# Scan stage of a recurrent layer: contraction in two halves over two steps, gating and projection one step later

## The diff under test

The contraction of a tile is issued in two halves of two state groups each, the first in the tile's last step, the second in the first step of the next tile, behind the projection of the tile two before. The gating moves from the second step of the next tile to its third, and turn and direct term with it. The projection moves to the first step of the tile after that. ScalarE's two copies move from behind the exponentials to the end of a step, one step later for the turn and two for the projection. The counting of the readers of N follows.

```diff
--- before.py
+++ after.py
@@ -866,13 +866,13 @@
             return min(t // STEPS + 1, NC)
 
         def norm_at(t):
-            return t // STEPS + max(t - 2, 0) // 4 + max(t - 3, 0) // 4
+            return t // STEPS + max(t - 3, 0) // 4 + max(t - 5, 0) // 4
 
         def turn_at(j):
-            return 2 * j + norms_until(4 * j + 5)
+            return 2 * j + norms_until(4 * j + 6)
 
         def project_at(j):
-            return 2 * j + 1 + norms_until(4 * j + 6)
+            return 2 * j + 1 + norms_until(4 * j + 8)
 
         block = ctx.enter_context(nc.Block())
 
@@ -992,17 +992,18 @@
                     pe.matmul(Y[:, 0:DI], xc[:, j % RING, c], d_diag[:, c], start=(c == 0), stop=False,
                               skip_group_check=True)
 
-            def contract(j):
+            def contract(j, half):
                 s = j % RING
-                pe.wait_ge(v_ok.sem, v_ok.at(4 * j + 3, 4))
-                if norms_until(4 * j + 3):
+                if half == 0:
+                    pe.wait_ge(v_ok.sem, v_ok.at(4 * j + 3, 4))
                     pe.wait_ge(c_ok.sem, c_ok.at(norms_until(4 * j + 3) - 1))
-                for n in range(4):
+                for n in range(2 * half, 2 * half + 2):
                     for q in range(4):
                         mm = pe.matmul(Y[q * B:(q + 1) * B, 0:DI], cd[:, s, q, n * B:(n + 1) * B],
                                        h[:, (4 * j + q) % HR, n * DI:(n + 1) * DI], start=False, stop=(n == 3),
                                        skip_group_check=True)
-                mm.then_inc(y_ok.sem, 1)
+                if half:
+                    mm.then_inc(y_ok.sem, 1)
 
             drive(0)
             drive(1)
@@ -1012,14 +1013,19 @@
                     drive(t + 2)
                 if t % STEPS == 0:
                     norm(t)
-                if t % 4 == 1:
-                    if j:
-                        turn(j - 1)
+                if t % 4 == 0 and j:
+                    if j > 1:
+                        project(j - 2)
+                    contract(j - 1, 1)
+                if t == 0:
+                    direct(0)
+                if t % 4 == 2 and j:
+                    turn(j - 1)
                     direct(j)
-                if t % 4 == 2 and j:
-                    project(j - 1)
                 if t % 4 == 3:
-                    contract(j)
+                    contract(j, 0)
+            project(NTILE - 2)
+            contract(NTILE - 1, 1)
             turn(NTILE - 1)
             project(NTILE - 1)
 
@@ -1077,16 +1083,17 @@
                 if t + 1 < L:
                     decay_exp(t + 1, 0)
                     decay_exp(t + 1, 1)
-                if t % 4 == 2 and j:
-                    turned(j - 1)
-                if t % 4 == 3 and j:
-                    projected(j - 1)
                 if t % STEPS == 0:
                     norm(t)
                 if t + 2 < L:
                     decay_tanh(t + 2)
                 if t % STEPS == 0:
                     scale_c(t)
+                if t % 4 == 3 and j:
+                    turned(j - 1)
+                if t % 4 == 1 and j > 1:
+                    projected(j - 2)
+            projected(NTILE - 2)
             turned(NTILE - 1)
             projected(NTILE - 1)
 
@@ -1132,7 +1139,7 @@
             for t in range(L):
                 decayed(t, 0)
                 decayed(t, 1)
-                if t % 4 == 1 and t > 4:
+                if t % 4 == 2 and t > 4:
                     gated(t // 4 - 1)
                 driven(t, 0)
                 driven(t, 1)
```

## What the kernel has to compute

```python
def step(h, inp):
    dA_t, dB_t, x_t, C_t, t = inp
    h = h * dA_t + dB_t * x_t[:, :, None]
    nrm = jnp.sqrt(jnp.sum(h * h, axis=(1, 2), keepdims=True))
    fac = jnp.minimum(20.0 / (nrm + 1e-08), 1.0)
    h = jnp.where(t % 10 == 0, h * fac, h)
    y = jnp.einsum('bdn,bn->bd', h, C_t) + D_param * x_t
    return (h, y)
...
x_ssm = jnp.swapaxes(ys, 0, 1)
x_out = x_ssm * (gate * jax.nn.sigmoid(gate)) @ W_out.T
scale = jax.nn.sigmoid(residual_scale) * 0.5
return x + scale * x_out
```

## The kernel as it stood

| | |
|---|---|
| median of 3 runs | 2201.38 us (2190.58 to 2217.7) |
| profiled execution, its own time | 2202.66 us |
| span of its trace | 2200.9 us |
| TensorE matmul busy | 1750.0 us (80%) |
| VectorE busy | 1411.3 us (64%) |
| ScalarE busy | 1093.5 us (50%) |
| GpSimd busy | 774.2 us (35%) |
| mean granted TensorE clock, as a share of its full speed | 0.842 |

### Its profile

How to read it: one execution, slowest core, us unless ns; L and a number is a source line. 1 busy time by engine, 2 the same in 40 slices (tenths; PEclk the granted TensorE clock), 3 DMA queues, 4 the chain that set the end, 5 groups by cost and what they waited for, 6 DMA issues and landing times. The chain is left out here.

```text
span 2200.9 us, 33024 instructions
## 1 busy us (share of the span) xinstructions
PE 1750.0 (80%) x10712; PEld 1018.4 (46%) x10712; DVE 1411.3 (64%) x2905; ACT 1093.5 (50%) x1773; POOL 774.2 (35%) x500
## 2 busy tenths in 40 slices
PE   4778888787787878777888889888888866777766
PEld 2334434434433444434555555555555444666653
DVE  3544554545545454436888777978778865788776
ACT  2222333322322232227778777878777854455543
POOL 1000000000000000007787768767776754333310
PEclk9898999889889898996789676968777877899888
DMA  4122222222222222217555444545445523111002
GB/s 155 67 85 74 91 72 91 87 81 87 91 91 80 82 81 81 78 64 152 138 133 150 120 125 117 149 120 150 120 128 141 135 75 97 57 57 51 26 2 77
DMA packets 257319, 212.28 MB, mean 96 GB/s; under 512 B 21440, under 2 KB 243648, under 8 KB 257184
## 3 DMA queue, kind: packets, MB, share of 16 engines
q1 hardware_dynamic: 257184, 210.69, 32.9%
HBM read 126.72 MB, written 83.89 MB: 96 GB/s over the span
## 5 line engine op out<-in xcount | busy, mean ns | idle before, releaser
L933 POOL TENSOR_TENSOR s_z<-s_a,s_dtb 128x1024 f32<-128x1024 f32 x256 | 595.5, 2363 | 9.2 <-DMA s_dtb<-dt 9.2
L958 PE MATMUL s_U<-s_dtx,s_bd 32*128 32x256 f32 x2048 | 355.7, 474 | 118.9 <-DVE s_h L1120 51.3
L1105 DVE TENSOR_TENSOR s_a<-s_h,s_dA 128x512 f32<-128x512 f32 x512 | 326.8, 678 | 33.4 <-ACT s_dA L1045 33.4
L1045 ACT ACTIVATE s_dA<-s_z 128x512 f32<-128x512 f32 x512 | 287.4, 594 | 90.0 <-DVE s_a L1105 83.5
L623 DVE TENSOR_TENSOR m_hid<-m_hb,m_pc 128x512 f32<-128x512 f32 x128 | 88.0, 687 | 380.7 <-PE m_pc L332 313.1
L958 PEld LDWEIGHTS s_U<-s_dtx,s_bd 32*128 32x128 f32 x2048 | 213.6, 222 | 242.7 <-issue 85.7
L1120 DVE TENSOR_TENSOR s_h<-s_a,s_U 128x512 f32<-128x512 f32 x460 | 293.4, 678 | 1.9 <-PE s_U L958 1.9
L304 POOL TENSOR_SCALAR m_pt<-m_mv 128x4 f32<-128x4 f32 x16 | 3.7, 230 | 779.6 <-DVE m_mv L635 779.6
L1037 ACT ACTIVATE s_z<-s_z 128x1024 f32<-128x1024 f32 x256 | 267.1, 1043 | 5.9 <-POOL s_z L933 5.9
L323 PE MATMUL m_gu<-m_xnT,m_gate_w 128*128 128x512 f32 x288 | 177.6, 702 | 86.1 <-DVE m_bcd L658 51.8
L510 ACT ACTIVATE m_sl<-m_gu 128x512 f32<-128x512 f32 x144 | 85.5, 594 | 229.2 <-PE m_gu L324 229.0
(11 more groups left out here) (187 smaller groups left out, 2596.4 us busy)
## 6 DMA issues: line engine op xcount, KB each, us to landing
bcd<-m_bcd SPq DMA_DIRECT2D x32, 1024.0 KB, 4.0
s_dtb<-dt SPq DMA_DIRECT2D x256, 128.0 KB, 2.9
s_dtx<-dtx SPq DMA_DIRECT2D x128, 128.0 KB, 3.0
s_bd<-bcd SPq DMA_DIRECT2D x128, 128.0 KB, 3.1
s_cd<-bcd SPq DMA_DIRECT2D x256, 64.0 KB, 2.8
xc<-m_xc SPq DMA_DIRECT2D x16, 512.0 KB, 2.7
G<-m_G SPq DMA_DIRECT2D x16, 512.0 KB, 2.9
dt<-m_dt SPq DMA_DIRECT2D x16, 512.0 KB, 2.9
```

The lines of the kernel that those rows point to most:

```text
L933: pool.tensor_tensor(z[:, t % ZR].rearrange("p (n d) -> p n d", n=4), a16[:], dtb[:, j % RING, t % 4].unsqueeze(1).broadcast_to([P, 4, DI] ...
L958: mm = pe.matmul(U[:, t % 2, n // 2, n % 2 * DI:(n % 2 + 1) * DI], bd[r, s, q, n % 2 * P:(n % 2 + 1) * P], dtx[r, s, q], start=True, stop= ...
L1045: act.activation(dA[:, at], z[:, t % ZR, at], ACT.Exp, scale=16.0).then_inc(dA_ok.sem, 1)
L1105: v.tensor_tensor(a[:, at], h[:, (t - 1) % HR, at], dA[:, at], ALU.mult).then_inc(v_ok.sem, 1)
```

## Timing with the edit

Slower: a run takes 2.5% more time than it did.

| | before | after |
|---|---|---|
| median | 2209.54 us (4 runs, 2190.58 to 2225.53) | 2258.66 us (4 runs, 2248.47 to 2264.88) |
| span of the trace | 2200.9 us | 2263.1 us |
| scan in the trace, from 1000 us on | 806 us | 870 us |
| mean granted clock, whole program | 0.842 | 0.802 |

The changed kernel is slower: ratio 1.0247, 95% interval 1.0154 to 1.0341, which leaves open whether by more than 2%. All of it lies in the scan; what comes ahead of it and behind it takes as long as before, and TensorE's busy time in the first 1000 us is 772.55 us before and 773.09 us after.

A forecast was written before the change was run, and what follows sets the result against it. VectorE's pairs of products and sums were taken to set the scan's pace. About 27 us off the gating's wait, 8 from ScalarE's copies and 5 at the norm made 40 us off, 2161 us, range 2095 to 2212 us.

The forecast's parts named there:

- no arithmetic goes or comes; only the order changes: Premise for the scan: the edit only reorders work, adding and removing none; 40 us off in all.
- The sum for the gating: Before a tile's gating: about 6.2 us of TensorE work must fit five VectorE pairs, 6.4 us; 27 us off if 34 wait.
- a slow TensorE is the limit by itself: In the scan TensorE is busy 697.89 of 806 us; where it falls behind, reordering only moves the wait, so less gain.
- The way to the slower side: Slow drive and projection ahead of the second half: 34 gatings wait 0.6 us longer each, 20 us in all, about 2221 us.
- The hope that the clock would hold better: TensorE's clock may hold better with a norm's pause filled by the projection and half a contraction; more gain, no size given.
- ScalarE's moved copies: Copies moved behind the next step's tanh hold up the exponentials before VectorE's products less: perhaps 8 us off.
- The 5 us forecast for the norm: On even norms half the contraction lies behind the norm instead of ahead of it: perhaps 5 us off.

## Looking back

### Why the prediction was wrong

A gain of 40 us was forecast, to 2161 us, with a range up to 2212 us. The kernel before took 2209.5 us and the changed one 2258.7 us, 2.5% slower (interval 1.5 to 3.4%). The main cause is the cut of the contraction with a drive between its halves: TensorE then stays at its low clock for much longer. The same stretch of its list, within one execution of the changed kernel, took 15.13 us at the low clock and 9.90 us at the full one. The mean granted clock of the scan fell from 0.77 to 0.68, TensorE's busy time there rose from 697.9 to 797.5 us with the same matmuls, and VectorE's wait for the contraction rose from 71.4 to 150.2 us.

- The step that failed is "no arithmetic goes or comes; only the order changes", and behind it the sum in which every TensorE piece kept its duration. The order set the clock. With the contraction put together again in its old place, and every other part of the change kept, the clock was 0.76 and the kernel took 2198.1 us; with it whole in the place of the second half, 0.79 and 2196.0 us. Around the start of a tile the changed kernel has half, drive, projection, half; with the drive moved ahead of both halves (and in every fifth tile the norm with it) it took 2198.7 us at 0.78. So a drive between the halves is worth some 60 us, and the projection between them costs nothing that shows.
- The sum for the gating, 6.2 us of TensorE work against 6.4 us of VectorE work, was made with durations of the full clock for the drives and the projection (1.13 and 0.71 us) and a mostly slow one for the contraction (3.27 us). At the low clock the trace after has 2.08 us for a drive, 1.94 us for a half and 1.22 us for the projection: 2.08 + 1.94 + 2.08 + 1.22 + 1.94 = 9.3 us against the same 6.4 us. In one low spell of 27 us two gatings wait 3.44 and 4.45 us; over the scan 41 wait, 3.7 us each, where 34 waited 2.1 us each.
- The prediction's warning that a slow TensorE is the limit by itself was right and is most of the story; it was taken as a cap on the gain. The way to the slower side was named (drive and projection ahead of the second half, all of them slow) but sized at 20 us, with the number of waiting tiles held at 34; the gating alone lost 78.8 us, because more tiles waited and each waited longer. The hope that the clock would hold better pointed the wrong way.
- For ScalarE's moved copies 8 us were forecast, and the wait for the exponentials fell by 25.4 us, from 33.4 to 8.0. In every kernel that ran with the copies moved it is 6.3 to 8.0 us, and 75.2 us in the one with the cut alone, where they stay; no run moves them by themselves. The 5 us forecast for the norm, with half the contraction behind it, did not come: its readout waited 38.4 us before, 37.5 after.
- The later gating does take its own wait away when the contraction is left whole, but that is worth little. With the contraction whole and the gating a step later, the wait before the gating fell from 71.4 to 15.5 us, while the norm's rose from 38.4 to 78.9 us and the sums' from 1.9 to 24.4 us. All the change without its cut gave 0.6% (0.2 to 0.9%).
- The cut by itself, put into the kernel before, took 2434.6 us, 9% slower, with the clock at 0.50 for the first 420 us of the scan of a longer execution. The changed kernel, with the same cut and the other moves, lost only 2.5%.

Not settled: why a drive between the halves holds the clock down and a projection does not. The two differ in the rows that they use (32 and 128) and in their length (2.08 and 1.22 us at the low clock), and no run parts these. Nor does a run part how far a TensorE that falls behind, and so has no pause, itself adds to the low spells. How often the clock rises is not enough either: with the direct term next to the first half it rose 54 times in the scan, against 31 in the changed kernel, but fell again sooner; the low spells took 569.2 us in all (562.9 in the changed kernel), and that kernel took 2309.3 us.

### What to carry to other kernels

Where TensorE's granted clock is well below 1 in the stretch that is changed, the durations of a reordered TensorE list can't be taken from the old trace: compare the spells of low clock and what ended them, and leave together the run of matmuls behind which the clock rose. A stretch that repeats in one trace at both clock levels shows what the level costs without a further run. A large operation that is cut to make room for smaller ones can cost more in clock than it saves in waiting; try the cut and the rest of the change apart from each other. Where the engine behind a wait is busy 87% of the stretch (697.9 of 806 us here), slack given to one wait can turn up again before the next, as it did with the whole contraction and the later gating.

### What the runs showed of the hardware

- TensorE stayed at the low clock through 27 us in which it was busy for 26.97 us. Being busy was not enough to raise the clock; the order in which the same matmuls stood decided. The Trainium skill, page "TensorE: Matmul & The Clock Gate", section "What's actually happening", has that the clock is throttled by default and that activity releases it. The trace agrees in so far as 32 of the 38 rises of the scan before come during or just behind a contraction, but not if activity is read as a busy engine. The Trainium skill, page "Perfetto Trace Analysis", section "Matmul Optimizations", holds it important that "matmuls execute back-to-back in batches". Here only some batches helped, since the matmuls of these 27 us were back to back as well.
- Swapping two neighbours in TensorE's list, half a contraction and a drive (with the norm, where one falls there), moved the scan's mean clock from 0.68 to 0.78 and the whole kernel by some 60 us of 2200.
- A half of the contraction takes 1.07 us at the full clock and 1.94 us at the low one; a drive 1.13 and 2.08 us. A stretch of the changed scan with the same list took 9.90 us at the full clock and 15.13 us at the low one.
